# Sixteen paired units instead of thirteen in a gated cross-attention and feed-forward kernel

## The chip, the cores and the metric

The kernel runs on one core of a Trainium2 chip. The metric is the device time of one execution in microseconds (us). The kernel before took 305.93 us, the median of three runs (305.01, 305.93 and 306.1). Two engines matter most here: PE (TensorE) does the matrix products, and DVE (VectorE) does most of the elementwise work between them. ACT (ScalarE) and POOL (GpSimd) do the rest, and SP issues nearly all transfers.

## The reference, cut to what matters

Four batches of 512 rows by 512 columns. Each row block first gets an attention part, then a gated feed-forward part with ternary weights:

```python
x = x + tanh(g_xattn[0]) * xattn(layernorm(x), ctx_1024, Wq, bq, Wk, bk)
# the feed-forward part, INTER = 1408, weights in {-1, 0, 1}
xf = layernorm(x).reshape(b * s, h)
g = einsum('th,ih->ti', xf, gate_w) * gate_s
u = einsum('th,ih->ti', xf, up_w) * up_s
hdn = silu(g) * u
x = x + tanh(g_ffn[0]) * (einsum('ti,hi->th', hdn, down_w) * down_s)
```

## The kernel before

The attention part of all batches comes first. What this change touches is the feed-forward part behind it.

**Units.** The 1408 inner features are cut into 11 units of 128. The work is numbered n = 11 x batch + unit, so n runs from 0 to 43: n = 11 is batch 1's first unit, n = 43 the very last. Each number is split in two halves (HI and LO, both f16), and each product is done once for either.

**A single unit.** `gate_up(n)` does 16 matmuls of 512 columns, first the gate product (into `GATE_BANK`), then the up product (into `UP_BANK`). ACT's `silu(n)` and DVE's `hidden(n)` turn them into the hidden values, ACT's `hidden_hi(n)` and DVE's `hidden_lo(n)` split these. The up product of the next unit writes the bank that `hidden(n)` reads, so it waits for `hidden_ready`. `down(n, t)` (two matmuls of 512 columns for each of four row tiles t) multiplies by the down weights and adds into `slot`.

**A pair.** Gate and up weights of one unit form a 2 by 2 block matrix, and the rows do too. Seven block products instead of eight give the same result (Strassen's scheme in Winograd's form). `pair(n, p)` does two units at once in seven products of 8 matmuls of 256 columns, and the downs of units n-3 and n-2 stand between them. In PE's order the products are P1, B21, T2, T1, B22, T3 and T4. T2, T1, B22 and T3 read sums of weight blocks (`W_sums`, `W_sums01`), which DVE has to make first: `weight_sums` adds four sums for a group of units, and PE waits for the semaphore `w_summed` ahead of T2. The sums of rows (`T_sums`) are made once for a batch, split, and turned by DMA transposes. DVE puts the seven products together: `gate_left`, `u2`, `u5`, `gate_right`, `up_right`, `up_left`, then `hidden_of_pair` twice and `hidden_lo` twice.

**Which units are paired.** `PAIRED = {1: 4, 2: 0, 3: 0}`: batch 1 from unit 4, batches 2 and 3 from unit 0, each to unit 9. That is 3 + 5 + 5 = 13 pairs; 18 units are single, among them the last of each batch (n = 21, 32, 43).

**The order of the work** is written out by hand: each engine has its own queue and its own list of what is done behind which unit, and semaphores tie them together. DVE's list behind unit n (the code under `for n, p in steps()`) holds besides `hidden` and `hidden_lo`: `weights_check(u)` (one pass over a unit's raw weights, 11 in all), `norm_lo`, `row_sums`, `row_sums_lo`, `row_stats2`, `variance2`, `shift2` (the second layer norm of later batches), `weight_sums` and `scale_out` (the output of a finished batch). The three raw weight buffers and the rows of batch 0 are dead once they are used, and the weight sums are laid over them.

**The end.** `last_downs()` does the last downs; tile 3 is done in two halves of 256 columns into banks of `sc`. DVE scales and adds each tile, and SP sends it out.

## Time and profile before

| what | value |
| --- | --- |
| median of three runs | 305.93 us |
| the profiled execution's own time | 306.5 us |
| its span, from first to last instruction | 304.8 us |
| PE busy | 296.4 us, 97% |
| DVE busy | 236.7 us, 78% |
| ACT busy | 159.9 us, 52% |
| POOL busy | 78.9 us, 26% |
| mean granted TensorE clock | 0.994 |

A start time in the rows below counts from the first instruction. Where PE is busy without a gap, each matmul's start follows the one before, and the last of them overlaps what comes behind; so the length of a stage is read from one start to the next, not from the busy time.

### The profile page before, as it was taken

Reading aid. Unit: us, or ns where it says so; the run is one execution under the profiler, and the core shown is the slowest. Engines: PE = TensorE matmul, PEld = TensorE weight load, DVE = VectorE, ACT = ScalarE, POOL = GpSimd, SP = SyncE. Lnnn points to the kernel's source line nnn. Section 1 sums busy time; section 2 is a strip of 40 time slices with the busy share of each in tenths; the row PEclk is TensorE's granted clock in tenths of the full one; section 3 lists DMA queues with packets and bytes.
Section 4 is the critical chain, followed back from the end, with each engine's and each line's share of the span. In section 5 each row is a group of like instructions: output and inputs, shape, how many; then the busy total and the mean of one; then the engine's idle time right before and its main releaser. Section 6 shows DMA issues by size and latency. Waiting matters only on the chain.

```text
span 304.8 us, 4622 instructions
## 1 busy us (share of the span) xinstructions
PE 296.4 (97%) x1746; PEld 199.4 (65%) x1746; DVE 236.7 (78%) x391; ACT 159.9 (52%) x243; POOL 78.9 (26%) x65
## 2 busy tenths in 40 slices
PE   7999999999999999999999999999999999999992
PEld 7688888886844444444477765777776677777641
DVE  3779879797856788877888887697887479788764
ACT  3797559977445656645536437264543323255320
POOL 1337433534100001002333551064336000410030
PEclk9999999999999999999999999999999999999997
DMA  7912990391204489003290441030732100030004
GB/s 261 426 74 60 419 385 0 72 230 79 98 5 147 165 167 280 3 0 69 52 220 6 94 87 29 2 70 4 136 71 84 56 0 3 0 140 1 0 2 144
DMA packets 34634, 31.56 MB, mean 104 GB/s; under 512 B 30256, under 2 KB 30512, under 8 KB 33200
## 3 DMA queue, kind: packets, MB, share of 16 engines
q1 hardware_dynamic: 34320, 30.69, 34.6%
q10 hardware_dynamic: 288, 0.52, 0.5%
q8 instruction: 16, 0.26, 0.3%
q14 instruction: 10, 0.08, 0.1%
HBM read 19.67 MB, written 4.19 MB: 78 GB/s over the span
## 4 chain that ended last, share of the span: by engine, by line
PE 81%; DVE 7%; ACT 4%; DMA 4%; POOL 2%; issue 1%; SPq 0%; DVEq 0%
PE sc L441 26%; PE slot L484 24%; PE sc L433 20%; PE slot L415 7%; DMA craw<-ctxT 2%; DMA xraw<-xT 2%; DVE st L836 1%; PE slot L370 1%; POOL xs L1223 1%; DVE mixT L857 1%; ACT xn L636 1%; DVE qk_mem L818 1%; ACT work L610 1%; DVE nmax L823 1%; POOL rs L1233 1%
## 5 line engine op out<-in xcount | busy, mean ns | idle before, releaser
L484 PE MATMUL slot<-W,hid 128*128 128x512 f16 x346 | 92.1, 379 | 0.0
L433 PE MATMUL sc<-rows,W 128*128 128x512 f16 x288 | 65.0, 379 | 0.0
L736 ACT ACTIVATE hid<-work 128x512 f16<-128x512 f32 x44 | 27.7, 630 | 58.7 <-DVE work L1015 31.6
L441 PE MATMUL sc<-rows,W_sums 128*128 128x256 f16 x416 | 53.9, 273 | 0.0
L441 PEld LDWEIGHTS sc<-rows,W_sums 128*128 128x128 f16 x416 | 40.7, 98 | 15.8
L433 PEld LDWEIGHTS sc<-rows,W 128*128 128x128 f16 x288 | 28.1, 98 | 33.8 <-issue 0.3
L484 PEld LDWEIGHTS slot<-W,hid 128*128 128x128 f16 x346 | 33.8, 98 | 21.2
L415 PE MATMUL slot<-mixT,xs 128*128 128x512 f32 x192 | 45.1, 392 | 0.1
L1020 DVE TENSOR_TENSOR hid<-work,hid 128x512 f16<-128x512 f32 x44 | 31.1, 715 | 12.4 <-ACT hid L736 11.8
L415 PEld LDWEIGHTS slot<-mixT,xs 128*128 128x128 f32 x192 | 35.7, 188 | 7.5 <-DVE mixT L857 0.3
L441 PE MATMUL sc<-rows,W 128*128 128x256 f16 x312 | 40.4, 273 | 0.0
L731 ACT ACTIVATE craw<-craw,usc 128x512 f32<-128x512 f32 x26 | 17.4, 714 | 43.2 <-issue 37.8
L441 PEld LDWEIGHTS sc<-rows,W 128*128 128x128 f16 x312 | 30.5, 98 | 11.8
L1271 POOL TENSOR_TENSOR xraw<-X,xraw 128x512 f32<-128x512 f32 x13 | 16.2, 1276 | 61.5 <-DVE craw L1030 34.3
L1223 POOL TENSOR_TENSOR xs<-xraw,xs 128x512 fp32r<-128x512 f32 x16 | 20.4, 1291 | 21.5 <-ACT xs L623 21.4
L1051 DVE TENSOR_TENSOR up_sum<-craw,sc 128x1024 f32<-128x1024 f32 x13 | 15.9, 1220 | 6.8 <-PE sc L441 6.8
L1015 DVE SCALAR_TENSOR_TENSOR work<-sc,usc,craw 128x512 f32<-128x512 f32 x18 | 13.5, 750 | 8.6 <-PE sc L433 4.9
L1063 DVE SCALAR_TENSOR_TENSOR work<-up_sum,usc,craw 128x512 f32<-128x512 f32 x26 | 18.4, 749 | 1.2
L718 ACT ACTIVATE craw<-sc,usc 128x512 f32<-128x512 f32 x18 | 12.2, 680 | 8.1 <-PE sc L433 7.9
L1239 POOL TENSOR_TENSOR rs<-ve,half 128x4 f32<-128x4 f32 x4 | 4.0, 1011 | 46.2 <-DVE ve L876 46.2
L857 DVE TENSOR_TENSOR mixT<-slot,mixT 128x1024 fp32r<-128x1024 f32 x8 | 9.8, 1222 | 5.5 <-ACT mixT L615 5.5
L927 DVE SCALAR_TENSOR_TENSOR wraw<-wraw,W 128x1536 f32<-128x1536 f32 x8 | 14.0, 1752 | 0.0
(116 smaller groups left out, 375.3 us busy)
## 6 DMA issues: line engine op xcount, KB each, us to landing
wraw<-wu SPq DMA_DIRECT2D x8, 768.0 KB, 4.7
xraw<-xT SPq DMA_DIRECT2D x4, 1024.0 KB, 5.6
X<-x SPq DMA_DIRECT2D x4, 1024.0 KB, 10.7
out<-xraw SPq DMA_DIRECT2D x3, 1024.0 KB, 3.9
up_sum<-wu SPq DMA_DIRECT2D x3, 768.0 KB, 4.7
craw<-ctxT SPq DMA_DIRECT2D x3, 512.0 KB, 6.8
out<-xraw SPq DMA_DIRECT2D x3, 256.0 KB, 2.7
craw<-ctxT ACTq DMA_DIRECT2D x2, 256.0 KB, 3.7
```

Source lines behind the costliest of these rows:

```text
L415: last = MM(slot[:, t, :], xs[:, xp, k, t * P:(t + 1) * P], mixT[:, ap, k, :], start=(h == 0 and n == 0), stop=(h == 1 and n == len(steps) ...
L433: last = MM(sc[:, (GATE_BANK, UP_BANK)[m], :], gate_up_weight(i, m, k), rows.rearrange("p e t l -> p (e t) l"), start=(k == 0 and ap == HI ...
L441: last = MM(sc[:, bank, j * H:(j + 1) * H], weight(n + j, which, k), rows_block(n // NU, ap, slice(blk, blk + 1))[:, 0, :, k, :], start=(j ...
L484: return MM(slot[:, t, :], hid16[:, hp, n % T, t * P:(t + 1) * P], down_weight(n), start=(n % NU == 0 and hp == HI), stop=(stop and hp == LO))
L731: A(silu_out[:, (n + j) % 2, :], gate_sum[:, j, :, :].rearrange("p r c -> p (r c)"), ACT.Silu, scale=usc[:, GATE, (n + j) % NU:(n + j) % N ...
L736: A(hid16[:, HI, n % T, :], hid[:, n % 2, :], ACT.Copy).then_inc(hid_hi, 1)
L927: V.scalar_tensor_tensor(out=raw, in0=raw, scalar=1.0, in1=W16[:, u, :], op0=ALU.mult, op1=ALU.not_equal, accum_out=odd[:, u:u + 1]).then_ ...
L1020: V.tensor_tensor(hid16[:, LO, n % T, :], hid[:, n % 2, :], hid16[:, HI, n % T, :], ALU.subtract).then_inc(hid_lo, 1)
L1051: V.tensor_tensor(up_sum[:, :, 1:3, :], gate_part, by_unit(3).unsqueeze(2).to_broadcast([P, 2, 2, H]), ALU.add).then_inc(up_right_kept, 1)
L1063: V.scalar_tensor_tensor(out=hid[:, (n + j) % 2, :], in0=up_sum[:, j, 0:2, :].rearrange("p r c -> p (r c)"), scalar=usc[:, UP, (n + j) % N ...
L1223: G.tensor_tensor(xs[:, LO, :, cols], xraw[:, :, cols], fl(xs[:, HI, :, cols]), ALU.subtract).then_inc(xt_lo, 1)
L1271: G.tensor_tensor(scaled[:, t, :], X[:, b * T + t, :], scaled[:, t, :], ALU.add).then_inc(y_ready, 1)
```

## The change

1. **Which units are paired.** `FIRST_PAIR, AFTER_PAIRS = 12, 44`: every unit from n = 12 to n = 43 is in a pair, 16 pairs in a row. Units 0 to 11 are single. The pair (32, 33) takes one unit of batch 2 and one of batch 3.
2. **Lag of the downs.** `LAG3 = NU`: PE goes over from one unit's lag to three units' lag at n = 10 and 11 (no downs there) instead of n = 13 and 14.
3. **Weight sums.** Five groups instead of three: units 2-4, 5-7, 0-1, 8-9 and 10. DVE makes them behind units 8, 10 and 11 and behind the pairs that begin at n = 16 and 18. The list of what each pair waits for (`sums_before`) follows.
4. **Row sums of batch 1** move from behind unit 9 to behind unit 4, with a tile of their own (`T_sums1`); statistics, checks, splits and shifts move to other places in DVE's, ACT's, POOL's and SP's lists.
5. **scale_out** goes to the pair whose downs finish a batch, in one of two layouts (`first`, `second`).
6. **The last downs** are in another order: unit 41's first, those of its tile 3 too, then unit 42's and 43's.

```diff
-PAIRED = {1: 4, 2: 0, 3: 0}
+FIRST_PAIR, AFTER_PAIRS = 12, 44
-LAG3 = NU + 3
...
+LAG3 = NU
...
+SUM_UNITS = (slice(2, 5), slice(5, 8), slice(0, 2), slice(8, 10), slice(10, 11))
         def pair_of(n):
-            b, i = n // NU, n % NU
-            if b in PAIRED and PAIRED[b] <= i <= NU - 2:
-                return sum((NU - 1 - PAIRED[a]) // 2 for a in range(1, b)) + (i - PAIRED[b]) // 2
-            return None
+            return (n - FIRST_PAIR) // 2 if FIRST_PAIR <= n < AFTER_PAIRS else None
         def sums_before(n):
-            return SUMS * (3 if n % NU < 2 else (1, 1, 2, 2)[(n % NU - 2) // 2])
+            return SUMS * {0: 3, 1: 3, 2: 3, 3: 4}.get(pair_of(n), len(SUM_UNITS))
...
             def last_downs():
                 a, y, z = LAST - 2, LAST - 1, LAST
-                order = [(0, a), (0, y), (1, a), (0, z), (1, y), (1, z), (2, a), (2, y), (2, z)]
+                pe.wait_ge(hid_lo, a + 1)
+                for t in range(T - 1):
+                    for hp in (HI, LO):
+                        down_step(a, t, hp, False)
+                pe.wait_ge(gate_right_kept, pair_of(y) + 1)
+                half_step(0, a)
+                pe.wait_ge(up_right_kept, pair_of(y) + 1)
+                half_step(1, a)
+                for t, n in [(0, y), (1, y), (0, z), (1, z), (2, y), (2, z)]:
...
+                for h in range(2):
+                    half_step(h, y)
+                    half_step(h, z).then_inc(bank_done, 1)
```

In DVE's list, behind a pair:

```diff
-                    if n in (NU + 4, NU + 6):
-                        row_stats2(3, (n - NU - 4, n - NU - 3))
-                    if n == NU + 8:
+                    if n == NU + 3:
+                        row_stats2(3, (2, 3))
+                    if n == NU + 5:
+                        weight_sums(3)
+                    if n == NU + 7:
+                        weight_sums(4)
                         variance2(3)
+                    if n == NU + 9:
+                        shift2(3)
```

In DVE's list, behind a single unit:

```diff
-                if n < 6:
+                if n == 1:
+                    weights_check(1)
+                    weights_check(2)
+                if n in (2, 3):
+                    weights_check(n + 1)
+                    norm_lo(1, n - 2)
+                    row_stats2(2, (n - 2,))
+                if n == 4:
+                    row_sums(1)
+                    row_stats2(2, (2,))
+                if n in (5, 7, 9):
                     weights_check(n)
-                if n in (2, 3):
-                    norm_lo(1, n - 2)
-                if n in (4, 5):
-                    row_stats2(2, (2 * n - 8, 2 * n - 7))
...
+                    weights_check(n + 1)
+                if n == 6:
+                    row_sums_lo(1, 0)
+                    row_sums_lo(1, 1)
+                    row_stats2(2, (3,))
+                if n == 8:
                     variance2(2)
+                    weight_sums(0)
+                    row_stats2(3, (0,))
+                if n == 10:
                     shift2(2)
+                    weight_sums(1)
                     V.reduce_sum(oddp[:, :], odd[:, :], AX.X).then_inc(odd_summed, 1)
                 if n == NU:
-                    for t in range(T):
-                        scale_out(0, t)
...
+                    weight_sums(2)
+                    row_stats2(3, (1,))
```

What this does to the queues is shown at three places. First DVE's queue of the kernel before, around units 10 and 11 (`work<-sc,usc,craw` is `hidden`, `hid<-work,hid` is `hidden_lo`, `xraw<-slot,dsb` is `scale_out`):

```order
L1015 SCALAR_TENSOR_TENSOR work<-sc,usc,craw 128x512 [waits hid_lo,up_ready,silu_done]
L1020 TENSOR_TENSOR hid<-work,hid 128x512 [waits hid_hi]
L914 TENSOR_TENSOR W_sums<-W 128x4x256 [waits w_checked,w_hi]
L916 TENSOR_TENSOR W_sums<-W 128x4x256
L919 TENSOR_TENSOR W_sums<-W_sums,W 128x4x256 [waits w_summed]
L922 TENSOR_TENSOR W_sums<-W,W_sums 128x4x256 [waits w_summed]
L1132 TENSOR_REDUCE oddp<-odd 128x1
L1015 SCALAR_TENSOR_TENSOR work<-sc,usc,craw 128x512 [waits hid_lo,up_ready,silu_done]
L1020 TENSOR_TENSOR hid<-work,hid 128x512 [waits hid_hi]
L1073 TENSOR_TENSOR xraw<-slot,dsb 128x512 [waits bank_done,dsb_ready] x4
```

The same place in DVE's queue of the changed kernel (`W_sums_52` is the tile `W_sums01`, and the last row is the first pair's `gate_left`):

```order
L932 TENSOR_TENSOR W_sums<-W_sums,W 128x3x256 [waits w_summed]
L934 TENSOR_TENSOR W_sums<-W,W_sums 128x3x256 [waits w_summed]
L1161 TENSOR_REDUCE oddp<-odd 128x1
L1027 SCALAR_TENSOR_TENSOR work<-sc,usc,craw 128x512 [waits hid_lo,up_ready,silu_done]
L1032 TENSOR_TENSOR hid<-work,hid 128x512 [waits hid_hi]
L929 TENSOR_TENSOR W_sums_52<-W 128x2x256 [waits w_checked,w_hi]
L930 TENSOR_TENSOR W_sums_52<-W 128x2x256
L932 TENSOR_TENSOR W_sums_52<-W_sums_52,W 128x2x256 [waits w_summed]
L934 TENSOR_TENSOR W_sums_52<-W,W_sums_52 128x2x256 [waits w_summed]
L886 BN_STATS st_1<-X 128x6 [waits x1_added]
L1042 TENSOR_TENSOR craw<-work,sc 128x2x256 [waits silu_done,p2_done,p1_kept]
```

The sums of units 0 and 1 now stand between unit 11's `hidden_lo` and the first pair; before, three more single units (12, 13 and 14) stood behind this place and ahead of the first pair. Next PE's queue of the changed kernel from the end of unit 11 on (`x7` is seven more matmuls):

```order
L437 MATMUL sc<-rows,W 128x512 [waits hidden_ready]
L437 MATMUL sc<-rows,W 128x512 x7
L445 MATMUL sc<-rows,W 128x256 [waits rows_in]
L445 MATMUL sc<-rows,W 128x256 x7
L488 MATMUL slot<-W,hid 128x512 [waits hid_lo]
L488 MATMUL slot<-W,hid 128x512
L445 MATMUL sc<-rows,W 128x256 [waits hidden_ready]
L445 MATMUL sc<-rows,W 128x256 x7
L488 MATMUL slot<-W,hid 128x512 x2
L445 MATMUL sc<-rows_56,W_sums_52 128x256 [waits w_summed,sums_in]
```

The last row is T2 of the pair (12, 13). It is the first product that needs weight sums, and it stands the same way in every pair. The third place is DVE's queue of the changed kernel from the last `up_left` of the pair (16, 17) to `u2` of the pair (18, 19):

```order
L1069 TENSOR_TENSOR up_sum<-up_sum,sc 128x2x256 [waits up_right_kept,p4_done]
L1075 SCALAR_TENSOR_TENSOR work<-up_sum,usc,craw 128x512 [waits hid_lo,up_left_kept,silu_done] x2
L1032 TENSOR_TENSOR hid<-work,hid 128x512 [waits hid_hi] x2
L929 TENSOR_TENSOR W_sums<-W 128x2x256 [waits w_checked,w_hi]
L930 TENSOR_TENSOR W_sums<-W 128x2x256
L932 TENSOR_TENSOR W_sums<-W_sums,W 128x2x256 [waits w_summed]
L934 TENSOR_TENSOR W_sums<-W,W_sums 128x2x256 [waits w_summed]
L1042 TENSOR_TENSOR craw<-work,sc 128x2x256 [waits silu_done,p2_done,p1_kept]
L1047 TENSOR_TENSOR craw<-work,sc 128x2x256 [waits p6_done]
```

The sums of units 8 and 9 stand behind one pair's last DVE work and ahead of the next pair's first. One pair later unit 10's sums stand in the same way. The kernel before makes its second group of sums behind units 13 and 14, and its third behind the single unit 21.

## Rows read from the trace of the kernel before

**Rows 1.** The page, busy time and share of PE.
```profile
PE 296.4 (97%) x1746; PEld 199.4 (65%) x1746; DVE 236.7 (78%) x391; ACT 159.9 (52%) x243; POOL 78.9 (26%) x65
```
**Rows 2.** PE's waits, whole span: engine, line, who released it, us, times, longest.
```profile
PE sc L386 <- DVE qk_mem L818: 0.7, 1, 0.7
```
**Rows 3.** The chain of waits in order of time: start, us, what.
```profile
130.94 3.45 PE sc L433 x16
134.40 1.73 PE slot L484 x8
136.12 3.45 PE sc L433 x16
...
187.27 0.87 PE sc L441 x8
...
215.97 0.87 PE sc L441 x8
...
218.58 0.87 PE sc L441 x8
```
**Rows 4.** Timeline of DVE, single units: start, us, engine, line, what, idle before.
```profile
87.89 0.75 DVE L1015 SCALAR_TENSOR_TENSOR work<-sc,usc,craw 128x512 f32<-128x512 f32 x1 [2.79 <-PE sc L433]
...
112.33 1.28 DVE L869 BATCH_NORM_STATS2 st<-X 128x6 f32<-128x512 f32 x2
...
114.17 0.75 DVE L1015 SCALAR_TENSOR_TENSOR work<-sc,usc,craw 128x512 f32<-128x512 f32 x1
...
116.22 1.75 DVE L927 SCALAR_TENSOR_TENSOR up_sum<-up_sum,W 128x1536 f32<-128x1536 f32 x1
...
119.58 0.75 DVE L1015 SCALAR_TENSOR_TENSOR work<-sc,usc,craw 128x512 f32<-128x512 f32 x1
...
131.61 0.69 DVE L892 TENSOR_TENSOR T_sums<-xn 128x512 f32<-128x512 f32 x1
...
133.53 0.69 DVE L897 TENSOR_TENSOR T_sums<-xn,T_sums 128x512 f32<-128x512 f32 x1
...
136.56 0.68 DVE L914 TENSOR_TENSOR W_sums<-W 128x1024 f16<-128x1024 f16 x1
...
139.09 0.16 DVE L1132 TENSOR_REDUCE oddp<-odd 128x1 f32<-128x11 f32 x1
...
147.92 2.35 DVE L901 TENSOR_TENSOR pieces<-T_sums,pieces 128x1024 f16<-128x1024 f32 x2
```
**Rows 5.** Timeline of DVE, first and last of the sums of two units.
```profile
187.77 0.42 DVE L914 TENSOR_TENSOR W_sums<-W 128x512 f16<-128x512 f16 x1
...
188.89 0.42 DVE L922 TENSOR_TENSOR W_sums<-W,W_sums 128x512 f16<-128x512 f16 x1
```
**Rows 6.** Timeline of DVE, the end of a pair in the steady part.
```profile
217.39 1.35 DVE L1020 TENSOR_TENSOR hid<-work,hid 128x512 f16<-128x512 f32 x2
```
**Rows 7.** Timeline near the start, PE's only wait for DVE in the span.
```profile
10.00 1.40 DVE L818 SCALAR_TENSOR_TENSOR qk_mem<-slot,small,qk_mem 128x512 fp32r<-128x512 f32 x2
...
11.55 0.47 PE L386 MATMUL sc<-qk_mem 128*128 128x512 f32 x1 [0.68 <-DVE qk_mem L818]
...
11.86 0.40 PE L387 MATMUL sc<-qk_mem 128*128 128x512 f32 x1
```
**Rows 8.** Stretch by stretch: us, busy by engine, then PEclk, DMA share, GB/s.
```profile
10.00:14.00 4.00, 3.32 (x14) 2.37 (x14) 3.64 (x7) 2.40 (x7) 2.40 (x1) 1.00 1.01 424
```
**Rows 9.** Timeline of the end.
```profile
295.06 0.69 DVE L1152 TENSOR_TENSOR xraw<-slot,dsb 128x512 f32<-128x512 f32 x1 [0.66 <-PE slot L484]
...
296.15 0.69 DVE L1152 TENSOR_TENSOR xraw<-slot,dsb 128x512 f32<-128x512 f32 x1 [0.34 <-PE slot L484]
...
297.25 1.47 PE L519 MATMUL sc<-W,hid 128*128 128x256 f16 x12
...
300.14 0.43 DVE L1165 TENSOR_TENSOR xraw<-work,xraw 128x256 f32<-128x256 f32 x1
```

More of the change, by code:

```diff
@@ L302, in _ @@
             for b in range(B - 1):
+                if b == 0:
+                    turn_rows(2)
+                    turn_sums(2)
                 sp.wait_ge(y_ready, (b + 1) * T)
@@ L305, in _ @@
                 if b == 0:
-                    turn_rows(2)
-                    turn_sums(2)
                     turn_rows(3)
@@ L502, in last_downs, with half_step @@
                 a, y, z = LAST - 2, LAST - 1, LAST
-                order = [(0, a), (0, y), (1, a), (0, z), (1, y), (1, z), (2, a), (2, y), (2, z)]
-                waited = 0
-                for t, n in order:
+                def half_step(h, n):
+                    for hp in (HI, LO):
+                        last = MM(sc[:, 2 + h, HALVES[h]], hid16[:, hp, n % T, (T - 1) * P:T * P], down_weight(n)[:, HALVES[h]],
+                                  start=(n == a and hp == HI), stop=(n == z and hp == LO))
+                    return last
+                pe.wait_ge(hid_lo, a + 1)
+                for t in range(T - 1):
+                    for hp in (HI, LO):
+                        down_step(a, t, hp, False)
[3 more added lines that the diff above has]
+                half_step(1, a)
+                waited = a
+                for t, n in [(0, y), (1, y), (0, z), (1, z), (2, y), (2, z)]:
                     if n > waited:
@@ L515, in last_downs @@
                         MM(sc[0:1, 0, 0:1], oddp[:, 0:1], ones[:, 0:1], start=True, stop=True).then_inc(odd_total, 1)
-                for h, half in enumerate(HALVES):
-                    for n in (a, y, z):
-                        for hp in (HI, LO):
-                            last = MM(sc[:, 2 + h, half], hid16[:, hp, n % T, (T - 1) * P:T * P], down_weight(n)[:, half],
-                                      start=(n == a and hp == HI), stop=(n == z and hp == LO))
-                    last.then_inc(bank_done, 1)
+                for h in range(2):
+                    half_step(h, y)
+                    half_step(h, z).then_inc(bank_done, 1)
             pe.wait_ge(ident_ready, 2)
@@ L763, in _ @@
                         row_sums_hi(3, 1)
-                    if b > 1 and i in (6, 8):
-                        shift(b, i - 6)
-                        shift(b, i - 5)
+                    if n in (2 * NU + 6, 2 * NU + 8):
+                        shift(2, n - 2 * NU - 6)
+                        shift(2, n - 2 * NU - 5)
+                    if n in (3 * NU + 5, 3 * NU + 7):
+                        shift(3, n - 3 * NU - 5)
+                        shift(3, n - 3 * NU - 4)
                     silu_pair(n, p)
@@ L899, in row_sums_lo, with weight_sums @@
             def row_sums_lo(b, h):
                 dve.wait_ge(sums_hi, 2 * (b - 1) + h + 1)
-                V.tensor_tensor(pieces[:, LO, T1 + 2 * h:T1 + 2 * h + 2, :, :], T_sums[:, 2 * h:2 * h + 2, :, :],
+                V.tensor_tensor(pieces[:, LO, T1 + 2 * h:T1 + 2 * h + 2, :, :], row_sums_of(b)[:, 2 * h:2 * h + 2, :, :],
                                 pieces[:, HI, T1 + 2 * h:T1 + 2 * h + 2, :, :], ALU.subtract).then_inc(sums_lo, 1)
-            def weight_sums(g, which):
-                u = (slice(2, 6), slice(6, 10), slice(0, 2))[g]
-                sums = (W_sums[:, 0:4, :, :], W_sums[:, 4:8, :, :], W_sums01[:, :, :, :])[g]
+            def weight_sums(g):
+                u = SUM_UNITS[g]
+                home = W_sums01[:, u.start % (NU - 3):u.start % (NU - 3) + u.stop - u.start, :, :] if g in (2, 4) else W_sums[:, u.start - 2:u.stop - 2, :, :]
@@ new lines, in weight_sums @@
+                dve.wait_ge(w_hi, u.stop)
+                dve.wait_ge(w_checked, (9, 10, NU, NU, NU)[g])
+                V.tensor_tensor(s1_, up0, up1, ALU.add).then_inc(w_summed, 1)
+                V.tensor_tensor(s3_, gate0, up0, ALU.subtract).then_inc(w_summed, 1)
+                dve.wait_ge(w_summed, g * SUMS + 1)
+                V.tensor_tensor(s2_, s1_, gate0, ALU.subtract).then_inc(w_summed, 1)
+                dve.wait_ge(w_summed, g * SUMS + 3)
+                V.tensor_tensor(s4_, gate1, s2_, ALU.subtract).then_inc(w_summed, 1)
@@ L1292, in _ @@
             rstd2(2)
-            for t in range(T):
-                add_rows(0, t)
-            beside_pair(NU + 4)
+            beside_pair(NU + 3)
             row_sums(2)
-            beside_pair(NU + 6)
+            beside_pair(NU + 5)
             norm_lo(2, 0)
             norm_lo(2, 1)
-            beside_pair(NU + 8)
+            beside_pair(NU + 7)
             row_sums_lo(2, 0)
@@ L1303, in _ @@
             rstd2(3)
+            beside_pair(NU + 9)
+            for t in range(T):
+                add_rows(0, t)
             beside_pair(2 * NU + 2)
```

132 lines of the change are left out of this document (53 added, 79 removed).

## The prediction, made before the changed kernel was run

> **What bounds the kernel now.** I read the page's busy times first: PE is busy for 296.4 of 304.8 us, every other engine for less than 80% [rows 1]. The list of PE's waits, read next, shows one wait worth a row behind the start-up, 0.7 us for DVE [rows 2]. So from about 12 us on PE's instructions decide the time. The chain of waits, read third, is PE alone from 57 us to the end, and gives its prices. A single unit's gate and up products last 3.45 us, its downs 1.73 us, and single units follow each other every 5.18 us (130.94 to 136.12). Three pairs with their downs take from 187.27 to 215.97, so 9.567 us each; one product of 8 short matmuls takes 0.872 us. A pair's third product, T2, starts 2.61 us into it (218.58 against 215.97) [rows 3]. Then DVE's timeline, because DVE makes everything that PE can come to wait for. All that DVE loses now is covered; the question is whether it still is.
>
> **The change part by part, first what it saves.** Three more pairs stand in for six single units. The downs are the same in number. Six singles cost PE 6 x 3.45 = 20.7 us, three pairs 3 x 7 x 0.872 = 18.3 us: 2.4 us less, if PE never waits.
>
> **DVE up to the first pair.** Now the first pair comes three units earlier, and all that has to be ready for it (eleven checks, batch 1's row sums, three groups of weight sums) is packed into fewer units. A single unit's own work holds DVE for 2.05 us (114.17 to 116.22, a stop for ACT's half in it), a check for 1.68 us (two from 116.22 to 119.58), a statistic for 0.64, the row sums of a batch 2.6 (131.61 to 133.53 and 0.69), their second halves 2.35, the sums of four units 2.53 (136.56 to 139.09), the reduction 0.16; the variance is what is left from 112.33 to 114.17 less two statistics, 0.56 [rows 4]. The sums of two units take 1.54 us, from 187.77 to the end of the last at 189.31 [rows 5]. Sums of three units, or of one, are in no row. For three units the bounds are those of two and of four, 1.5 and 2.5, and I take the middle, 2.0. For one unit the lower bound is four times DVE's shortest row here, 0.16, so 0.6; the upper is that of two units, 1.54. The step from two units to four is about 0.5 us a unit, so I take 1.0.
>
> By the Trainium skill ("VectorE: DVE Perf Modes", the section on the TRN2 errata) a VectorE add takes its cycle count plus 151 cycles at 0.96 GHz; with the half cycle count for 16-bit data (its section on the perf-mode tiers) four adds would come to about 2.2 us for three units and 1.2 us for one, as a page's estimate. It would move the forecast by about half a microsecond and is not in the sum.
>
> From unit 1's `hidden` at 87.9 us [rows 4] to unit 11's, DVE has ten units (20.5), ten checks (16.8), two `norm_lo` and two `row_sums_lo` (4.7), five statistics (3.2), row sums (2.6), variance (0.6), two groups of three units (4.0), the shift and the reduction (0.3): 52.7 us, so unit 11's `hidden` starts at 140.6. I went through it unit by unit, and DVE comes later than PE's product behind each unit from 2 on, by 0.3 us at first, by 1.8 at unit 10. PE is at unit 11 earlier than before: without unit 9's downs in between, `gate_up(11)` starts at 134.40 and ends at 137.85 [rows 3]. The first pair would start there, and its T2 at 140.46. But T2 waits for the sums of units 0 and 1, which stand behind unit 11's `hidden_lo`: 140.6 + 2.05 + 1.54 = 144.2. PE's start behind a wait costs a little more: in the one wait that the trace shows, DVE ends at 11.40, PE starts at 11.55, and its first matmul lasts 0.07 us longer than the next [rows 7]. With 0.2 for it T2 starts at 144.4, **3.9 us late**. Part of this shows ahead of T2: the up product of unit 11 waits for `hidden(10)` (0.8 us), and B21 for `hidden(11)` (up to 1.9 us in all).
>
> What waits behind: on PE everything; on DVE `gate_left` and the other sums of this pair, which come about 0.7 us after T2 starts. T3 and T4, which need them, come 3.9 and 5.2 us after T2, so this does not add. The four `scale_out` in this pair (0.6 us each) put DVE back by about 2.4 us; the next T3 still has some 1 us to spare. The same holds at the pair (34, 35). At (24, 25) they stand as before.
>
> **Sums between two pairs.** In the steady part, `hidden_lo` of a pair ends at 217.39 + 1.35 = 218.74 us, 2.77 us into the next pair [rows 6], and the next T2 stands at 2.61. Nothing between them now needs the other. The sums of units 8 and 9 come there, 1.54 us, and the next T2 is the first that needs them: 2.77 + 1.54 + 0.2 - 2.61 = **1.9 us**. Unit 10's sums come one pair later, 1.0 us: 2.77 + 1.0 + 0.2 - 2.61 = **1.4 us**. These waits do not depend on a backlog: DVE's work behind a pair starts from PE's own T4, so it moves with PE, and an earlier stop does not cover a later one. In the kernel before no sums stood so: those of the trace end at 189.31 and are read 2.61 us behind 187.27, at 189.88, because a single unit ahead of the pair let DVE be done earlier.
>
> **Other moves.** Transfers: `turn_sums(1)` goes out behind unit 6 instead of unit 12, over 15 us ahead of its use; batch 2's and 3's row transposes leave in the pairs before their use by two or more; the first output goes out one pair ahead of `scale_out(1)`, about 20 us after POOL is let at it. Weight loads wait for checks that are at most 1 us later. I cost all of these at nothing; if one of them were late, it would show as a wait ahead of a pair's P1 or T2.
>
> **The end.** The last single unit is gone. Without any stop the last pair starts at 137.85 + 15 x 9.567 = 281.35 and ends at 290.92. Its two `hidden_lo` end 2.10 and 2.77 us into what follows [rows 6], at 293.0 and 293.7. PE has unit 41's downs for it (3 x 0.43 + 0.44 = 1.7 us), then waits until 293.2 for unit 42, does tiles 0 and 1, and unit 43's tile 0 until 294.5. From there DVE is last. Before, it began tile 0 at 295.06 and tile 1 at 296.15, of which 0.34 were a wait, and ended at 300.57 [rows 9]. Now it begins tile 0 at 294.6, tile 1 at 295.35, and has the same 4.42 us from there: 299.8. So the end comes only 0.8 us earlier, not 2.4: 0.6 go to PE's stop, and the rest to DVE, which no longer hides behind unit 41's last downs. PE is done by 296.7 and does not decide.
>
> **The sum.** -0.8 + 3.9 + 1.9 + 1.4 = +6.4 us on a span of 304.8: 311.2. The profiled execution took 306.5, which is 0.6 above the median of the runs. To the median of 305.93 it makes **312.3 us**.
>
> **The rivals.**
> - *The waits are covered and the sum of PE's work decides.* This needs DVE to be through its sums before T2 at all three places. For it speaks that PE hardly waited for DVE in any of the stages before [rows 2]; against it that the two waits between pairs come from rows alone. Time: 305.93 - 0.8 = 305.1; with the end covered too, 303.5. It turns from one side to the other where the three waits together are worth 0.8 us. I give 5 in 100 to about 305.1 and 4 in 100 to less than 304.4.
> - *DVE keeps pace in the single units.* My chain over eleven units adds up some forty numbers; if DVE had 4 us less there, only the two waits between pairs would stay: 312.3 - 3.9 = 308.4. The unit-by-unit offsets speak against it. 8 in 100.
> - *TensorE's clock falls.* Around the first pair PE would stand still for 3.9 us within some 9 us. The trace has one stretch with a stop: from 10 to 14 us PE was busy for 3.32 of 4.00 us, and the granted clock stayed at 1.00, so at 2.4 GHz [rows 8]. A longer stop is in no row. If the clock fell to 1.2 GHz, a pair would take twice its 9.567 us, so some 5 to 10 us more: about 320. 6 in 100. The Trainium skill ("TensorE: Matmul & The Clock Gate", the section on HAM oscillation) says that a stream of matmuls broken by waits can fall back to half rate again and again. By that rule the time would be this rival's; the trace's short stop without a fall does not bear it out.
> - *The backlog spreads.* The four `scale_out` behind the first pair's late start could make the second pair late as well, by 1 us or so. It is within my range.
>
> **How the numbers follow.** The forecast has 77 in 100. Its own range is from the unknown sums: two groups of three units, each 0.5 up or down (1.0), one unit's from -0.4 to +0.5, and PE's starts: 310.9 to 313.9. To leave out no more than 2 in 10, I take in the second rival and a spread backlog in part: 308.8 to 314.8. A measurement of this kernel can tell about 0.5% from no change, 1.5 us. Slower than 307.5: 77 + 8 + 6 = 91 in 100. Within: 5. Faster than 304.4: 4.
>
> **What would show it.** PE's list of waits gets rows for DVE's weight sums: one stop of some 2 us ahead of T2 in the first pair, behind shorter ones for `hidden`; one of 1.9 us in the fourth pair, one of 1.4 us in the fifth; and no other between there and the last pair. DVE should be busy without a pause, but for ACT's halves, from unit 2 to unit 11. The steady pair stays at 9.57 us. At the end PE waits 0.6 us ahead of unit 42's downs, and DVE runs without a pause for 5.2 us to its last instruction. Wrong would be: T2 of the fourth pair without a wait (then the sums don't stand where I read them), a granted clock below 1 before 298 us, or a pair of over 10 us anywhere else.

## The result and the profile after

The changed kernel takes 312.38 us, the median of six runs (311.75 to 313.11), against 305.5 us for the kernel before (six runs, 304.73 to 306.1): a ratio of 1.0222, interval 1.0204 to 1.024. It is slower by 6.9 us. The forecast was 312.3, slower by 6.4. Two executions far out of line, one of 630.98 us of the kernel before and one of 1753.05 us in a later run, count in no number below.

The page of the changed kernel, busy times and PE in 40 slices:

```profile
PE 294.4 (95%) x1818; PEld 205.4 (66%) x1818; DVE 250.4 (81%) x417; ACT 161.0 (52%) x246; POOL 79.0 (25%) x65
...
PE   7999999999999999987999789999999999999990
...
PEclk9999999999999999999999999999999999999997
```

PE is busy for 2.0 us less than before [rows 1], close to the 2.4 us that three more pairs save, and yet its span is 5.5 us longer: 310.3. Two dips stand in its slices, and the granted clock has none. The list of PE's waits of the changed kernel behind the start-up (engine, line, who released it: us in total, times, longest) says what they are; before, only one wait for DVE was long enough to be listed [rows 2]:

```profile
PE sc L445 <- DMA rows<-pieces: 1.7, 1, 1.7
...
PE sc L445 <- DVE W_sums L934: 1.5, 1, 1.5
PE sc L445 <- issue: 1.2, 1, 1.2
PE sc L445 <- DVE work L1027: 1.0, 1, 1.0
PE slot L488 <- DVE hid L1032: 0.4, 1, 0.4
PE sc L437 <- DVE work L1027: 0.3, 1, 0.3
```

In order of time they are these, from PE's timeline of the changed kernel (start, us, what, in brackets the standing ahead of it). The rows without a bracket are P1 of the pairs that begin at n = 12, 18, 20 and 22:

```profile
135.57 1.90 PE L437 MATMUL sc<-rows,W 128*128 128x512 f16 x8 [0.33 <-DVE work L1027]
137.31 1.04 PE L445 MATMUL sc<-rows,W 128*128 128x256 f16 x8
...
139.77 1.05 PE L445 MATMUL sc<-rows,W 128*128 128x256 f16 x8 [0.99 <-DVE work L1027]
...
142.71 1.03 PE L445 MATMUL sc<-rows,W_sums 128*128 128x256 f16 x8 [1.46 <-DVE W_sums L934]
...
168.79 1.04 PE L445 MATMUL sc<-rows,W 128*128 128x256 f16 x8
...
173.30 1.03 PE L445 MATMUL sc<-rows,W_sums 128*128 128x256 f16 x8 [1.73 <-DMA rows<-pieces]
...
180.25 1.04 PE L445 MATMUL sc<-rows,W 128*128 128x256 f16 x8
...
184.22 1.03 PE L445 MATMUL sc<-rows,W_sums 128*128 128x256 f16 x8 [1.20 <-issue]
...
191.17 1.04 PE L445 MATMUL sc<-rows,W 128*128 128x256 f16 x8
```

The first pair's T2 starts at 142.71, the fourth's 4.51 us into its pair, the fifth's 3.97, where a T2 that waits for nothing starts at 2.61 [rows 3]. So the last two are late by 1.90 and 1.36 us. The brackets count only the time in which nothing ran and come out shorter (1.73 and 1.20), so I go by starts.

The traces differ in their start-up (unit 1's `hidden` starts between 86.71 and 88.37 us in the eleven of them), so they are set side by side from unit 1's `hidden` (87.89 us before [rows 4], 87.00 after) to DVE's last end (300.57 before [rows 9], 305.99 after). That stretch is 212.68 us before and 218.99 after: 6.31 us longer. Counted the same way, PE would have started the first pair's T2 without waits 52.57 us behind unit 1's `hidden`; it started at 55.71, 3.14 us late. The waits make 3.14 + 1.90 + 1.36 = 6.40 us. So the 2.40 us that the pairs save are given back almost whole at the end. This account is good to about 0.2 us: in a later run without waits here, T2 starts 52.41 us behind `hidden`, not 52.57, which makes the first lateness 3.30.

The end of the changed kernel, PE, DVE and POOL, from the timeline:

```profile
298.74 1.47 PE L488 MATMUL slot<-W,hid 128*128 128x512 f16 x6 [0.44 <-DVE hid L1032]
...
300.02 1.27 POOL L1342 TENSOR_TENSOR xraw<-X,xraw 128x512 f32<-128x512 f32 x1 [31.48 <-DVE xraw L1168]
...
300.24 0.69 DVE L1171 TENSOR_TENSOR xraw<-slot,dsb 128x512 f32<-128x512 f32 x1 [0.30 <-PE slot L488]
...
300.92 0.67 DVE L1171 TENSOR_TENSOR xraw<-slot,dsb 128x512 f32<-128x512 f32 x1
301.25 1.27 POOL L1291 TENSOR_TENSOR xraw<-X,xraw 128x512 f32<-128x512 f32 x1
...
301.63 1.44 DVE L1178 TENSOR_TENSOR xraw<-X,xraw 128x512 f32<-128x512 f32 x1
...
302.99 0.68 DVE L1171 TENSOR_TENSOR xraw<-slot,dsb 128x512 f32<-128x512 f32 x1
...
305.56 0.43 DVE L1184 TENSOR_TENSOR xraw<-work,xraw 128x256 f32<-128x256 f32 x1
```

From tile 1's scale to the last end DVE took 4.42 us before and takes 5.07 now. One row explains it: the add of tile 1 (L1178) lasts 1.44 us, and it starts while POOL's add is running. Tile 2's add takes 0.69, and tile 1's took 0.77 before:

```profile
295.83 1.27 POOL L1271 TENSOR_TENSOR xraw<-X,xraw 128x512 f32<-128x512 f32 x1
...
296.88 0.77 DVE L1159 TENSOR_TENSOR xraw<-X,xraw 128x512 f32<-128x512 f32 x1
```

POOL's own queue has a part in it. It adds tile 3 first and then tile 0. Before, that first add was over when tile 0's scale ended. Now it lasts until 301.29, 0.36 us behind the end of that scale, so POOL's last add starts 1.01 us behind the start of tile 0's scale instead of 0.77, while DVE comes to its own add sooner. The step from POOL's end to DVE's last end is 3.47 us in both kernels (297.10 to 300.57, 302.52 to 305.99).

### The profile page after: what moved, and what is told of

Its sections match the earlier page's. It is cut to its first block, busy times and chain, and to the rows that moved or that the text cites. A ratio compares the mean times of both kernels' runs of the same rounds, so it can differ in the third digit from the quotient of the medians.

```text
span 310.3 us, 4811 instructions
## 1 busy us (share of the span) xinstructions
PE 294.4 (95%) x1818; PEld 205.4 (66%) x1818; DVE 250.4 (81%) x417; ACT 161.0 (52%) x246; POOL 79.0 (25%) x65
## 4 chain that ended last, share of the span: by engine, by line
PE 40%; DVE 3%; POOL 3%; issue 3%; DMA 1%; SPq 0%; ACT 0%; DVEq 0%; POOLq 0%
PE sc L445 25%; PE slot L488 14%; POOL pieces L1278 1%; DMA rows<-pieces 1%; DVE work L1075 1%; DVE xraw L1171 1%; DVE hid L1032 1%; POOL T_sums L1269 0%; POOL T_sums L1274 0%; POOL T_sums L1272 0%; SPq L269 0%; POOL T_sums L1270 0%; DVE xraw L1085 0%; DVE xraw L1184 0%; DVE work L1182 0%
## 5 line engine op out<-in xcount | busy, mean ns | idle before, releaser
L488 PE MATMUL slot<-W,hid 128*128 128x512 f16 x346 | 94.8, 379 | 0.4 <-DVE hid L1032 0.4
L445 PE MATMUL sc<-rows,W_sums 128*128 128x256 f16 x512 | 66.3, 273 | 4.4 <-DMA rows<-pieces 1.7
L445 PEld LDWEIGHTS sc<-rows,W_sums 128*128 128x128 f16 x512 | 49.9, 98 | 24.5 <-issue 3.6
L445 PE MATMUL sc<-rows,W 128*128 128x256 f16 x384 | 49.8, 273 | 1.0 <-DVE work L1027 1.0
L746 ACT ACTIVATE craw<-craw,usc 128x512 f32<-128x512 f32 x32 | 21.4, 714 | 52.9 <-issue 52.9
L445 PEld LDWEIGHTS sc<-rows,W 128*128 128x128 f16 x384 | 37.5, 98 | 15.8 <-DVE work L1027 1.5
L437 PE MATMUL sc<-rows,W 128*128 128x512 f16 x192 | 43.4, 379 | 0.3 <-DVE work L1027 0.3
L437 PEld LDWEIGHTS sc<-rows,W 128*128 128x128 f16 x192 | 18.6, 98 | 23.0 <-DVE work L1027 0.8
L1063 DVE TENSOR_TENSOR up_sum<-craw,sc 128x1024 f32<-128x1024 f32 x16 | 19.5, 1220 | 7.6 <-PE sc L445 7.4
L1075 DVE SCALAR_TENSOR_TENSOR work<-up_sum,usc,craw 128x512 f32<-128x512 f32 x32 | 23.7, 783 | 1.3
L1058 DVE TENSOR_TENSOR craw<-craw,sc 128x512 f32<-128x512 f32 x16 | 11.0, 688 | 7.7 <-PE sc L445 7.4
L1053 DVE TENSOR_TENSOR craw<-craw,sc 128x512 f32<-128x512 f32 x16 | 11.0, 687 | 7.5 <-PE sc L445 7.2
```

Source lines behind the costliest of these rows:

```text
L437: last = MM(sc[:, (GATE_BANK, UP_BANK)[m], :], gate_up_weight(i, m, k), rows.rearrange("p e t l -> p (e t) l"), start=(k == 0 and ap == HI ...
L445: last = MM(sc[:, bank, j * H:(j + 1) * H], weight(n + j, which, k), rows_block((n + j) // NU, ap, slice(blk, blk + 1))[:, 0, :, k, :], st ...
L488: return MM(slot[:, t, :], hid16[:, hp, n % T, t * P:(t + 1) * P], down_weight(n), start=(n % NU == 0 and hp == HI), stop=(stop and hp == LO))
L746: A(silu_out[:, (n + j) % 2, :], gate_sum[:, j, :, :].rearrange("p r c -> p (r c)"), ACT.Silu, scale=usc[:, GATE, (n + j) % NU:(n + j) % N ...
L1063: V.tensor_tensor(up_sum[:, :, 1:3, :], gate_part, by_unit(3).unsqueeze(2).to_broadcast([P, 2, 2, H]), ALU.add).then_inc(up_right_kept, 1)
L1075: V.scalar_tensor_tensor(out=hid[:, (n + j) % 2, :], in0=up_sum[:, j, 0:2, :].rearrange("p r c -> p (r c)"), scalar=usc[:, UP, (n + j) % N ...
```

## The experiments

Three things were open. Is the fourth pair's wait due to DVE's sums, as predicted, or to the transfer that the profile names? Is the first pair's wait DVE's queue alone? And what makes the end? Lengths "from `hidden` to the end" are the stretch defined above, from the profiled execution of each kernel.

### The sums between the pairs, one pair earlier

```diff
                     if n == NU + 3:
-                        row_stats2(3, (2, 3))
+                        weight_sums(3)
                     if n == NU + 5:
-                        weight_sums(3)
+                        weight_sums(4)
                     if n == NU + 7:
-                        weight_sums(4)
+                        row_stats2(3, (2, 3))
                         variance2(3)
```

> The changed kernel with the weight sums of units 8-9 and of unit 10 made one pair earlier each (behind the pairs that begin at n = 14 and 16), the two row statistics one or two pairs later. Theory: T2 of the fourth pair waits 1.90 us and T2 of the fifth 1.36 us for these sums, so both waits go and the time falls by 3.3 us, from 312.4 to 309.1. Rival: the trace puts the fourth pair's wait down to a row transpose that lands at 173.29 us, 0.01 us before T2 starts. If that transfer is the cause, the wait of about 1.7 us stays in the fourth pair and only the fifth pair's goes: 311.0.

Measured: 309.04 us (four runs, 308.04 to 309.18), ratio to the kernel before 1.0095, interval 1.007 to 1.0119. The stretch is 215.76 us, 3.23 less than with the changed kernel. PE's list of waits:

```profile
PE sc L445 <- DVE W_sums L934: 1.5, 1, 1.5
PE sc L445 <- DVE work L1027: 1.0, 1, 1.0
...
PE slot L488 <- DVE hid L1032: 0.4, 1, 0.4
PE sc L437 <- DVE work L1027: 0.3, 1, 0.3
```

Both waits between pairs are gone (the fourth T2 starts 2.61 us into its pair); the transposes were left as they were. The edit also put the statistics later; that they had no part in the wait is shown further down, by a run without any statistics ahead of the fourth pair, in which the stop is still 1.73 us. So the row `<- DMA rows<-pieces` named the wrong one. The transfer landed at 173.29 us and DVE's last sum ended at 173.20, PE started at 173.30: the profile puts a wait down to whatever came last, and this one came last by chance. The code told more than the row: T2 waits for `up_left_kept`, `w_summed` and `sums_in`, and the transfer that landed belonged to batch 2's rows, for which this pair doesn't wait.

### A lighter way to the first pair

The sums of units 0 and 1 are made behind unit 10 (the rows that they are laid over are free once `hidden(10)` may start), those of units 5 to 7 and the last check behind unit 11. The sums of units 5 to 7 are needed by the third pair only.

```diff
-SUM_UNITS = (slice(2, 5), slice(5, 8), slice(0, 2), slice(8, 10), slice(10, 11))
+SUM_UNITS = (slice(2, 5), slice(0, 2), slice(5, 8), slice(8, 10), slice(10, 11))
...
-            return SUMS * {0: 3, 1: 3, 2: 3, 3: 4}.get(pair_of(n), len(SUM_UNITS))
+            return SUMS * {0: 2, 1: 2, 2: 3, 3: 4}.get(pair_of(n), len(SUM_UNITS))
...
                 if n == 10:
                     shift2(2)
                     weight_sums(1)
-                    V.reduce_sum(oddp[:, :], odd[:, :], AX.X).then_inc(odd_summed, 1)
                 if n == NU:
                     weight_sums(2)
-                    row_stats2(3, (1,))
+                    weights_check(10)
...
                     if n == NU + 3:
-                        row_stats2(3, (2, 3))
+                        row_stats2(3, (1, 2, 3))
```

Not shown here: the reduction goes behind the first pair, the four `scale_out` stand together ahead of the two `hidden`, and the lines that say what each group of sums and the first pair wait for follow.

> The changed kernel with DVE's work ahead of the first pair cut to what the first pair needs: the sums of units 0 and 1 stand behind unit 10 instead of behind unit 11, those of units 5 to 7 and the last check behind unit 11, one statistic and the reduction later, and in the pair that finishes a batch all four scale_out stand ahead of the two hidden. Theory: the first pair's T2 came 3.14 us late because of DVE's queue alone; now it comes on time, T3 at most 0.2 us late: 312.4 - 3.1 = 309.3. Rival: DVE's work is only pushed back, gate_left or the scale_out come late and PE waits in front of T3 or in the second pair for most of it: above 311.

Measured: 311.21 us (four runs, 310.54 to 312.51), ratio 1.0168, interval 1.0146 to 1.019. That is 1.9 us over what the theory said, and over the rival's bound. But the rival's reason does not hold either. PE's timeline from the first pair to the fifth, every row with standing ahead of it:

```profile
144.32 1.05 PE L445 MATMUL sc<-rows,W_sums 128*128 128x256 f16 x8 [0.18 <-DVE craw L1042]
...
153.09 1.05 PE L445 MATMUL sc<-rows,W_sums 128*128 128x256 f16 x8 [0.27 <-ACT work L739]
...
172.64 1.87 PE L445 MATMUL sc<-rows,W_sums 128*128 128x256 f16 x8 [2.69 <-issue]
...
185.08 1.03 PE L445 MATMUL sc<-rows,W_sums 128*128 128x256 f16 x8 [1.20 <-issue]
```

The first pair's T2 is on time. What is left ahead of the first T3 and the second B22 looks like 0.45 us in the brackets; by starts it is more: the first three pairs take 9.92, 10.08 and 9.74 us (starts at 137.45, 147.37, 157.45 and 167.19), so 1.03 us over three steady ones. The larger loss lies in the fourth pair, whose wait grew from 1.73 to 2.69 us, and whose T2 then lasted 1.87 us instead of 1.03. The stretches around it (us, busy by engine, then the granted clock, DMA share, GB/s) show why:

```profile
168.00:170.00 2.00, 1.96 (x15) 1.13 (x12) 1.88 (x4) 0.91 (x2) 0.38 (x1) 1.00 0.63 120
170.00:172.60 2.60, 0.00 (x0) 0.00 (x0) 2.57 (x7) 2.06 (x4) 0.00 (x0) 0.95 1.00 190
172.60:173.50 0.90, 0.86 (x5) 0.62 (x6) 0.54 (x1) 0.00 (x0) 0.28 (x1) 0.50 1.13 210
173.50:174.50 1.00, 1.00 (x6) 0.69 (x5) 0.00 (x0) 0.00 (x0) 1.00 (x1) 0.50 0.12 23
174.50:176.00 1.50, 1.50 (x9) 0.78 (x6) 0.69 (x1) 0.00 (x0) 1.50 (x2) 0.58 0.00 0
```

The granted clock fell from 1.00 to 0.50, so from 2.4 to 1.2 GHz, at the end of the stop, and was back at 1.00 before 176. For about 3.1 us PE did half the work. By starts it lost 1.50 us: from this T2 to the next pair's start at 181.10 are 8.46 us, where a steady pair has 6.96. The growth of the stop itself, 1.0 us, would be the third statistic and a late DVE: this needed a run of its own (below).

The trace is that of the slowest of the four executions (312.51 us). From the changed kernel's 312.38, the first wait (3.3 us less), the small waits (1.0 more) and the longer stop (0.9 more) make 311.0, close to the median of the four (311.21) without the clock's fall; with its 1.5 us they make the 312.5 of the traced execution. Whether the clock fell in the other three is not shown: their mean granted clocks are 0.992, that of the traced one 0.991.

### Two scales ahead of the adds

```diff
             for t in range(T - 1):
                 dve.wait_ge(bank_done, b * T + t + 1)
                 V.tensor_tensor(scaled[:, t, :], slot[:, t, :], dsb[:, :], ALU.mult).then_inc(out_free, 1)
...
-                else:
-                    dve.wait_ge(out_free, b * T + t + 1)
-                    dve.wait_ge(shifted, b * T + t + 1)
-                    V.tensor_tensor(scaled[:, t, :], X[:, b * T + t, :], scaled[:, t, :], ALU.add).then_inc(y_last, 1)
+            last_add(1)
+            last_add(2)
```

`last_add(t)` holds the three lines that are taken out.

> The changed kernel with one exchange at the end: DVE scales tiles 0, 1 and 2 first and then adds tiles 1 and 2, instead of scale 1, add 1, scale 2, add 2. Theory: add 1 lasts 1.44 us because it reads two SBUF tiles while POOL's last add (301.25 to 302.52) does, and it ends 0.55 us behind POOL's end; a scale, which reads PSUM, isn't held. With scale 2 in front, add 1 starts about when POOL is through and lasts under 1 us, and the end comes 0.6 us earlier: 311.8. Rival: the add's length has nothing to do with POOL; then it is as long in its new place and the time stays at 312.4.

Measured: 312.42 us (five runs, 312.05 to 312.87), ratio 1.0211, interval 1.0194 to 1.0229. The times show no gain; the forecast of 311.8 was missed. The trace does show one: the stretch is 218.27 us, 0.72 less, and the time is won in the place foreseen:

```profile
302.63 1.27 POOL L1294 TENSOR_TENSOR xraw<-X,xraw 128x512 f32<-128x512 f32 x1
...
303.14 0.69 DVE L1176 TENSOR_TENSOR xraw<-slot,dsb 128x512 f32<-128x512 f32 x1 [0.17 <-PE slot L488]
303.75 1.30 DVE L1172 TENSOR_TENSOR xraw<-X,xraw 128x512 f32<-128x512 f32 x2
```

The scale, one of whose inputs is in PSUM, takes its usual 0.69 us in the middle of POOL's add; both adds together take 1.30. So the add's length did depend on where it stood against POOL's, and the rival is out. An effect of 0.6 us is within the intervals of these times, and whether it reaches the total stays open by the times alone.

### The last downs in the old order

The function `last_downs` of the kernel before stands in the changed kernel, nothing else is different.

```diff
-                for t, n in [(0, y), (1, y), (0, z), (1, z), (2, y), (2, z)]:
+                order = [(0, a), (0, y), (1, a), (0, z), (1, y), (1, z), (2, a), (2, y), (2, z)]
+                for t, n in order:
```

> The changed kernel with the last downs in the order of the kernel before. Theory: the wait for unit 42's hidden_lo and DVE's chain of 5 us behind tile 0 set the end, and neither depends on where unit 41's downs stand; PE's wait grows from 0.4 to about 1.7 us, (0, z) is done within 0.2 us of now, and PE is still done over 0.5 us before DVE needs its last half: 312.4 within 0.3. Rival: the new order is worth the work that it puts into the wait, 1.3 us, and the old one costs that: 313.7.

Measured: 311.85 us (five runs, 311.68 to 311.95), ratio 1.0195, interval 1.0178 to 1.0212. PE's wait grew to 1.7 us, as it should, and the stretch is 218.99 us, to the hundredth that of the changed kernel:

```profile
PE slot L488 <- DVE hid L1021: 1.7, 1, 1.7
```

The new order of the last downs is worth nothing in the stretch. Tile 1's scale comes later here (1.09 us behind tile 0's instead of 0.68), and tile 1's add is held for less time in exchange:

```profile
301.44 1.27 POOL L1280 TENSOR_TENSOR xraw<-X,xraw 128x512 f32<-128x512 f32 x1
...
302.25 1.01 DVE L1167 TENSOR_TENSOR xraw<-X,xraw 128x512 f32<-128x512 f32 x1
```

It ends 0.55 us behind POOL's add, as in the changed kernel, and the last end comes 3.47 us behind POOL's, as there. So what decides is the chain through DVE's scale of tile 3 and POOL's two adds, which doesn't depend on the order of the downs. In time the old order is not slower. It is 0.5 us faster than the changed kernel, a little outside the 0.3 that was expected, but the two intervals overlap.

### A longer stop

```diff
-                    if n == NU + 3:
-                        row_stats2(3, (2, 3))
                     if n == NU + 5:
+                        row_stats2(3, (2, 3))
                         weight_sums(3)
```

> The changed kernel with its two row statistics moved from behind the pair (14, 15) to behind the pair (16, 17), ahead of the sums of units 8 and 9. No work is added. Theory: the fourth pair's wait grows by their 1.2 us, from 1.7 to 2.9 us of standing, and as in the second run (2.7 us of standing, then 2.7 us at a granted clock of 0.5) the clock falls behind it, which costs another 1.4 us: 315.0. Rival 1: the fall in the second run had another cause (where it lay in time, or what ran before); then only the wait counts: 313.6. Rival 2: the wait belongs to the row transpose; then nothing changes: 312.4.

Measured: 314.29 us (four runs: 313.7, 314.14, 314.44 and 314.7), ratio 1.0284, interval 1.0258 to 1.0311. The stop grew to 2.92 us, so it belongs to DVE's list a second time (and the row names the transfer a second time):

```profile
PE sc L445 <- DMA rows<-pieces: 2.9, 1, 2.9
```

The median lies between the two values. The profiled execution is the fastest, 313.7 us, its stretch is 1.18 us longer than the changed kernel's, which is the wait alone, and its clock stays at 1.00 behind the stop; that is rival 1. The three others are 0.4 to 1.0 us slower with a mean granted clock of 0.989, 0.986 and 0.986, against 0.991 for the profiled one. A mean of 0.005 less over 313 us is a bit over 3 us at half the clock, and no execution of any other kernel here is below 0.991. So the clock may have fallen behind the stop in some of these executions. That is an inference and stays open: for the three there is no trace of the place, and executions of one kernel without such a stop also differ by up to 0.006 in their mean clock (0.994 to 1.0 for the kernel before) and by as much as 1.4 us in time.

### The second run again, with the statistics elsewhere

```diff
-                    if n == NU + 3:
-                        row_stats2(3, (1, 2, 3))
...
                     if n == NU + 7:
                         weight_sums(4)
+                        row_stats2(3, (1, 2, 3))
                         variance2(3)
```

> The kernel with the lighter way to the first pair once more, with the three statistics of batch 3 behind the pair (18, 19) instead of behind the pair (14, 15). Theory: the 2.69 us of standing ahead of the fourth pair's T2 came from these statistics, which made DVE late for the pair (16, 17); without them the stop is the sums' own 1.7 us, the clock stays at 1.00 behind it, and the time is what the second run should have shown: 312.4 - 3.1 + 0.4 = 309.7. Rival: the clock fell there because the work came earlier, not because of the length of the stop; then it falls again and the time stays near 311.

Measured: 309.2 us (three executions, 308.93 to 309.75), ratio 1.0108, interval 1.009 to 1.0126. The stop ahead of the fourth T2 is 1.73 us again, and the granted clock shows no dip before the last slice:

```profile
PEclk9999999999999999999999999999999999999997
...
170.66 1.03 PE L445 MATMUL sc<-rows,W_sums 128*128 128x256 f16 x8 [1.73 <-DMA rows<-pieces]
```

So the first pair's wait was DVE's queue. T2 starts at 139.20, 52.41 us behind unit 1's `hidden`, 3.30 us earlier than in the changed kernel. The stretch is 216.56 us, only 2.43 less, because the first two pairs now take 9.92 and 10.08 us: 0.86 us of small waits by starts, not the 0.45 that the brackets show. The longer stop of the second run came from three statistics in the wrong pair, and the clock kept its level at the same early place behind the shorter stop, so the rival is out. The median of the second run missed its forecast by 1.9 us: 1.0 for the small waits and 0.9 for the stop.

### All of it together

> Sixteen pairs with the edits of three earlier runs together: sums of units 8-9 and 10 one pair earlier, DVE's work ahead of the first pair cut down, both scales ahead of the adds at the end; the three statistics of batch 3 stand behind the pair that begins at n = 18. Theory: with the 3.14 us ahead of the first T2 and the 3.26 us of the fourth and fifth pair gone, less 0.45 us of small waits that the second run showed in the first two pairs, and without the fall of the clock that it had: 312.4 - 3.1 - 3.3 + 0.4 - 0.6 = 305.8, which is the time of the kernel before within 0.5%, because the 2.4 us that three more pairs save are given back at the end and in the small waits. Rival: the clock's fall in the second run comes from the earlier first pair and not from the longer stop; then it comes here too and the time is over 307.5.

Measured: 306.01 us (twelve runs, 305.36 to 308.14) against 305.77, ratio 1.0017, interval 1.0 to 1.0034. No T2 waits any more, and the stretch is 212.59 us, 0.09 less than before. Sixteen pairs without the waits are worth as much as thirteen, not more. Of the 2.4 us that the pairs save, 0.86 go into the same small waits of the first two pairs (9.93 and 10.07 us), the rest into the end, where PE still waits 0.4 us for `hidden_lo`.

### Fifteen pairs

```diff
-FIRST_PAIR, AFTER_PAIRS = 12, 44
+FIRST_PAIR, AFTER_PAIRS = 12, 42
```

and `last_downs` as in the kernel before; the rest is the kernel of the section before.

> The same kernel with fifteen pairs: units 42 and 43 are single again and the last downs stand in the order of the kernel before. Theory: at the end DVE decides, and a last pair costs DVE more behind PE's last product than it saves PE: PE gets 0.8 us more, but its wait for unit 42's hidden_lo (0.4 us) goes and DVE's chain starts behind less work. Against the kernel before, two more pairs save 1.6 us, small waits in the first two pairs take 0.45: 1.0 to 1.2 us under the kernel before, 304.8. Rival: PE's work decides at the end too; then it is 0.8 us slower than with sixteen pairs, about 306.6.

Measured: 305.31 us (twelve runs, 304.92 to 305.88), ratio 0.9987, interval 0.9973 to 1.0. The interval just touches 1, so a gain in time is not shown; the stretch is 212.32 us, 0.36 under the kernel before and 0.27 under sixteen pairs. The rival's 306.6 is out: PE's work does not decide at the end. But the 0.46 us in time are half of the forecast. The small waits of the first two pairs are one reason, 0.86 us by starts where 0.45 were put in. The trace of the end gives another:

```profile
294.17 1.27 POOL L1286 TENSOR_TENSOR xraw<-X,xraw 128x512 f32<-128x512 f32 x1
...
294.49 0.69 DVE L1168 TENSOR_TENSOR xraw<-slot,dsb 128x512 f32<-128x512 f32 x1 [0.35 <-PE slot L488]
...
295.79 0.69 DVE L1168 TENSOR_TENSOR xraw<-slot,dsb 128x512 f32<-128x512 f32 x1 [0.60 <-PE slot L488]
```

With single units last, PE's work for tile 2 comes later, and the scale that was put forward now waits 0.60 us for it.

### Fifteen pairs, adds in the old order

> The fifteen-pair kernel with scales and adds at the end in the old order (scale 1, add 1, scale 2, add 2). Theory: in the fifteen-pair trace the last scale waits 0.60 us for PE, a gap in which add 1 could stand; POOL's add still holds add 1 for a moment, but the end comes 0.3 us earlier: 305.0, a time that can hardly be told from 305.3, so the trace decides: from the start of tile 0's scale to DVE's last end 5.5 to 5.6 us, not 5.9. Rival: POOL's add (about 1.27 us from 0.77 us behind that start) holds add 1 as long as in the changed kernel, and nothing is gained.

Measured: 305.25 us (twelve runs, 304.33 to 305.95) against 306.05 for the kernel before on the same chip, ratio 0.9979, interval 0.9961 to 0.9997. From tile 0's scale to DVE's last end it is 5.51 us, from 294.26 to 299.77, against 5.87 in the run before: the theory's number. The stretch is 211.96 us, 0.72 under the kernel before. This is the fastest of the kernels here. It is 0.2% under the kernel before, and 1 lies just outside its interval; against fifteen pairs in the other order (0.9973 to 1.0) the times can't tell. POOL's add from 295.04 to 296.31 now holds the add of tile 1 for a moment only:

```profile
296.08 0.77 DVE L1170 TENSOR_TENSOR xraw<-X,xraw 128x512 f32<-128x512 f32 x1
```

## Why the prediction came out

The time was right (312.3 against 312.38), and so were the direction and the three waits behind it. The end was not, and the first pair's wait was priced too high. The two misses, 0.8 us down and 0.7 us up, cancel; that the number was hit to 0.1 us is luck.

- **PE's own work, -2.4 us.** The steady pair takes 9.57 us as before (from 191.17 to the next at 200.74), PE is busy 2.0 us less.
- **The first pair, +3.9 us: measured 3.14.** The mechanism holds: two shorter waits for `hidden` and one for the sums, and the wait goes when DVE's list is cut. The size missed by 0.8 because the chain of DVE was priced too high. From unit 1's `hidden` to unit 11's I had 52.7 us and it took 51.97. A row's duration is a little longer than the step from one start to the next: a statistic steps by 0.60 us where I took 0.64, a second half by 1.14 where I took 1.18. By terms, the four second halves took 4.54 us for 4.7, the five statistics 3.01 for 3.2, the row sums 2.53 for 2.6, the variance 0.49 for 0.6, the shift and the reduction 0.15 for 0.3. The term without a row, the sums of three units, came out at 2.00 as taken. The last step, from unit 11's `hidden` to T2, was 3.74 us, and 3.79 by my numbers.
- **The fourth and the fifth pair, +1.9 and +1.4 us: measured 1.90 and 1.36.** The first run shows it: both go when the sums stand one pair earlier. The estimate for one unit's sums, 1.0 us, was 1.01 (183.11 to 184.12).
- **The end, -0.8 us: measured -0.1.** The step that failed is "has the same 4.42 us from there". It took 5.07, because DVE came to tile 1's add sooner and POOL to its last add later, and the add was held. I had priced the chain by the trace of before and not asked what else runs beside it now; POOL is in no term of the sum. PE's stop there was 0.44 us, against the 0.6 that I forecast.
- **"No other wait between there and the last pair"** held. The scale_out pushed DVE back in the first pair and PE felt nothing.
- **The clock.** It did not fall in the changed kernel: around the first pair PE stood for 0.33, 0.99 and 1.46 us, in all no stop was longer than 1.73 us, and the granted clock stayed at 1.00. As a rival it had a real core, which the second run showed: behind 2.69 us of standing the granted clock was 0.50 for some 3.1 us. The section on HAM oscillation of the Trainium skill ("TensorE: Matmul & The Clock Gate") says that a matmul stream broken by waits can fall back to half rate. The trace of the second run agrees for one stop. But in the trace of the run with the longer stop, 2.92 us, it stayed at 1.00, so such a stop does not always bring it down.
- **That three waits are the loss, and the end eats the gain**, is what the combined run shows: with all three gone the kernel is back at the time of the one before. The 2.4 us of PE's work are saved and not seen: there, 0.86 us go into small waits of the first two pairs and the rest into the end.

## What to carry to other kernels

Look for a place one whole period ahead for work that a bottleneck engine waits for: here 2.5 us of sums right ahead of their use in two pairs cost 3.3 us, and the same sums one pair earlier cost nothing. When the bottleneck's work is cut, look at what ends last behind it: the sixteenth pair saves PE 0.8 us, and yet the kernel with fifteen pairs and two single units at the end was 0.7 us faster in time (305.31 against 306.01) and 0.27 us in the stretch. And a wait's named releaser is only the one that came last; read the instruction's own waits before believing it.

## What the runs showed of the hardware

- **An add of DVE is held by an add of POOL.** Before, the add of tile 1 started at 296.88 and took 0.77 us; after, it started at 301.63 and took 1.44. Both ended 0.55 us behind the end of POOL's add (297.10 and 302.52). So did the add of 1.01 us with the old last downs (302.25, POOL's end 302.71), and within 0.01 us that of 0.77 us in the last run (296.08, POOL's end 296.31). A scale of DVE with one input in PSUM was not held in the same place (0.69 us in the third run). The Trainium skill ("SBUF — State Buffer", the section on who interferes with whom) says that a VectorE instruction with two SBUF inputs contends with a GpSimd instruction that reads SBUF, and that the one that issues later blocks until the first is through. The rows agree: DVE's add starts later and ends 0.55 us behind POOL's, however long they run side by side, and the scale, with one input in PSUM, is not held.
- **The clock behind a stop.** 1.73 us of standing left the granted clock at 1.00 (the changed kernel and the second run with the statistics elsewhere), 2.69 us halved it in the one execution traced, 2.92 us left it at 1.00 in the one traced. What it did in the other executions is not shown.
- **Sums of 16-bit data in pieces.** Four adds of 256, 512, 768 and 1024 elements take 0.9, 1.5, 2.0 and 2.5 us from the first start to the start of what follows, in rows of 0.28, 0.42, 0.55 and 0.68 us. Interpolating between neighbours was good enough here.
